# Delta attention by units of two sequences, each unit's preparation placed inside the unit before it

**Profiler page.** One profiled execution on the slowest core, in us unless ns is written; L12 is line 12 of the kernel. 1 busy time (PEld: TensorE's weight loads), 2 busy tenths in 40 slices (PEclk: granted clock), 3 DMA queues, 4 the chain that ended last, 5 costly groups with the idle time before them and its releaser, 6 DMA issues. The chain is left out here.

```text
span 6629.2 us, 96867 instructions
## 1 busy us (share of the span) xinstructions
PE 5475.9 (83%) x35290; PEld 3647.5 (55%) x35290; DVE 2983.2 (45%) x5969; ACT 2371.1 (36%) x5456; POOL 1988.1 (30%) x2799
## 2 busy tenths in 40 slices
PE   5778759986666888888888888888888799989998
PEld 3455444443333666556666556666656545556775
DVE  3354431112223555565555555555556566642112
ACT  3344331112113434444444444444444255531110
POOL 1132110000000555434455533455533443312001
PEclk9888879998787988989988989988889899989999
DMA  3000020000100000000000000000000100004554
GB/s 80 0 0 0 0 78 0 0 0 11 42 4 17 15 11 11 15 15 9 15 15 7 15 15 15 9 15 7 15 15 15 46 4 1 1 18 171 174 174 137
DMA packets 150293, 197.65 MB, mean 30 GB/s; under 512 B 36192, under 2 KB 106336, under 8 KB 147808
## 3 DMA queue, kind: packets, MB, share of 16 engines
q1 hardware_dynamic: 115616, 144.51, 6.8%
q10 hardware_dynamic: 29136, 30.54, 1.4%
q0 software_dynamic: 5120, 16.78, 0.7%
HBM read 154.98 MB, written 36.83 MB: 29 GB/s over the span
## 5 line engine op out<-in xcount | busy, mean ns | idle before, releaser
L1208 POOL TENSOR_TENSOR d_M<-d_M,d_dec 128x512 f32<-128x512 f32 x64 | 100.9, 1605 | 2118.5 <-ACT d_dec L1141 2118.5
L1048 PE MATMUL ps<-d_xT,d_wqkv 128*128 128x512 f32 x1536 | 722.6, 625 | 0.0
L1431 POOL TENSOR_TENSOR d_KQ<-d_KQ,d_dec 128x256 f32<-128x256 f32 x896 | 602.6, 693 | 182.1 <-PE ps L1272 112.9
L1183 DVE SCALAR_TENSOR_TENSOR d_conv<-d_raw,d_cw,d_conv 128x512 f32<-128x512 f32 x576 | 588.2, 1021 | 57.9 <-issue 24.7
L1272 PE MATMUL ps<-d_KQ,d_kS 128*64 128x64 f32 (+1 forms) x5120 | 434.1, 267 | 172.2 <-POOLq L1434 112.0
L1048 PEld LDWEIGHTS ps<-d_xT,d_wqkv 128*128 128x128 f32 x1536 | 305.6, 201 | 379.9 <-issue 376.0
L1272 PEld LDWEIGHTS ps<-d_KQ,d_kS 128*64 128x64 f32 (+1 forms) x5120 | 402.7, 179 | 203.1 <-POOLq L1434 131.9
L1345 DVE TENSOR_TENSOR d_M<-ps,d_maskf 128x256 f32<-128x256 f32 x448 | 189.9, 424 | 513.0 <-PE ps L1272 498.1
L1398 ACT ACTIVATE d_Y<-ps,d_rowm 128x256 f32<-128x256 f32 x256 | 121.8, 479 | 609.6 <-PE ps L1292 609.6
L2323 PE MATMUL ps<-e_xs,e_w 128*112 128x256 f32 x1472 | 321.5, 380 | 0.0
L1432 POOL TENSOR_TENSOR d_kS<-d_kS,d_dec 128x256 f32<-128x256 f32 x448 | 311.5, 695 | 0.0
(11 more groups left out here) (435 smaller groups left out, 10922.5 us busy)
## 6 DMA issues: line engine op xcount, KB each, us to landing
e_w<-in_L_ffn_w SPq DMA_DIRECT2D x46, 896.0 KB, 7.8
e_w<-in_L_ffn_w ACTq DMA_DIRECT2D x23, 896.0 KB, 6.7
d_M<-scratch SPq DMA_DIRECT2D x16, 1024.0 KB, 5.1
e_xr<-rows_in SPq DMA_DIRECT2D x23, 512.0 KB, 3.9
rows_out<-e_rows SPq DMA_DIRECT2D x23, 512.0 KB, 6.3
rows_in<-zero SPq DMA_DIRECT2D x2, 4096.0 KB, 13.8
g_w<-in_L_attn_W SPq DMA_DIRECT2D x2, 2816.0 KB, 19.6
d_wqkv<-in_L_attn_Wq SPq DMA_DIRECT2D x17, 256.0 KB, 3.2
```

Of the source, the lines that this page charges most:

```text
L1048: mm = pe.matmul(ps[:, u % 3, :], wqkv[:, n, k, :], xT[:, k, L * b:L * b + L], start=(k == 0), stop=(k == KD - 1))
L1183: dve.scalar_tensor_tensor(out, raw[:, u % 3, t:t + L], cw[:, n, bass.ds(h, 1), t], out, ALU.mult, ALU.add)
L1431: pool.tensor_tensor(kq2[:, q], kq2[:, q], D1.broadcast_to((P, nblk, w)), ALU.mult)
```

**Starting point.**

| | us |
|---|---|
| median of 3 runs | 6627.66 |
| profiled execution, own time | 6631.02 |
| span of its trace | 6629.2 |
| TensorE busy | 5475.9 (83%) |
| VectorE busy | 2983.2 (45%) |
| ScalarE busy | 2371.1 (36%) |
| GpSimd busy | 1988.1 (30%) |
| mean granted TensorE clock | 0.896 |

**Reference program.**

```python
def step(S, inp):                       # S: 128 x 128 for each sequence and head
    qt, kt, vt, gt, bt = inp
    S = S * jnp.exp(gt)[..., :, None]
    u = (vt - jnp.einsum('bhk,bhkv->bhv', kt, S)) * bt[..., None]
    S = S + kt[..., None] * u[..., None, :]
    ot = jnp.einsum('bhk,bhkv->bhv', qt, S)
    return (S, ot)
...
q = short_conv(hidden_states @ Wq, conv_q_w)      # 4 taps in time, then silu; k and v alike
g = -jnp.exp(A_log) * jax.nn.softplus((hidden_states @ Wfa @ Wfb) + dt_bias)
beta = jax.nn.sigmoid(hidden_states @ Wb)
q, k = l2norm(q) * D ** (-0.5), l2norm(k)
o = kda_scan(q, k, v, g, beta)                    # the scan of step over 512 tokens
o = rmsnorm(o, o_norm_w) * jax.nn.sigmoid(hidden_states @ Wga @ Wgb)
return o.reshape(B, T, H * D) @ Wo
```

**Change tried.** The 64 pairs of head and sequence become 32 units of two sequences. While a unit runs its levels and its state recurrence, the next unit's preparation is issued on the same engines between their steps: one projection in each of six levels, between the next level's pair products and the update of the inverse; its convolution on VectorE after that update; gates, norms and the transposed v around the steps of the recurrence. Tiles that both units use have two halves. The convolution reads the projection from PSUM, and the copies of it on ScalarE go. Four units are laid out in the body of a loop of 7 rounds, with one barrier for each round; one unit is prepared alone ahead of the loop, and four run behind it. The output projection uses 4 PSUM banks instead of 8. The 128-row matrix products of the levels of width 1, 2 and 32 are cut into two halves of 64, as those of width 4 to 16 were. The cut diff:

```diff
-                    def strips(w):
-                        g = P // 2 if 4 <= w <= 16 else P
+                    def strips(w):
+                        g = P // 2 if w <= 32 else P
                         return [slice(n, n + g) for n in range(0, P, g)]
...
+                    def level(u, l, w):                     # TensorE
...     # M x T, and the turned T, for each of two sequences
                         if l < LAST:
-                            pairs(l + 1, LEVELS[l + 1])
+                            pairs(u, l + 1, LEVELS[l + 1])
...
+                        if u < nprep:
+                            project(u, l - 1)
+                        for s in range(NS):
+                            pe.wait_ge(S["l_yc"], 12 * u + NS * (l - 1) + s + 1)
...     # N x Y, which ends the level
+                    for u in range(steps):                  # TensorE
+                        if main:
+                            pairs(u, 0, LEVELS[0])
+                        if prep:
+                            gates(u)
+                        if main:
+                            y0(u)
+                            pairs(u, 1, LEVELS[1])
+                        for l in range(1, LAST + 1):
+                            if main:
+                                level(u, l, LEVELS[l])
+                            elif prep:
+                                project(u, l - 1)
...     # out_gate, recur 0, q_squares, recur 1, k_squares, recur 2 and 3, diagonal
+                        if main:
+                            project_out(u)
+                        if prep:
+                            v_turned(u)
...
+                        for l in range(1, LAST + 1):        # VectorE
+                            if main:
+                                if l < LAST:
+                                    dve.drain()
+                                    mask(u, l + 1, LEVELS[l + 1])
+                                update(u, l, LEVELS[l])
+                            if prep:
+                                convolve(u, l - 1)
...
+                        src, out = ps[:, 4 + J % 2, :], conv[:, J % 3, :]
+                        dve.tensor_scalar(out, src, cw[:, n, bass.ds(head(u), 1), 3], None, ALU.mult)
...
+                        for l in range(3, LAST + 1):        # ScalarE
+                            if main:
+                                level(u, l, LEVELS[l])
+                            if prep:
+                                silu(u, l - 2)
+                        if main:
+                            recur(u, 0)
+                        if prep:
+                            tanh(u)
...     # recur 1, silu 5, recur 2, k_norm, recur 3, v_beta
-        with nc.Fori(0, H) as h:
-            Sp.fresh()
...
+        emit(0, 0, 1, 0)                                    # emit(first head, units, units prepared, ...)
+        with nc.Fori(0, H // 2 - 1) as i:
+            emit(2 * i, SUB, SUB, 1)
+        emit(H - 2, SUB, SUB - 1, 1)
```

More of the change, by code:

```diff
@@ L1011, in delta_attention @@
[L1011 to L1020, removed]
-        with nc.Fori(0, H) as h:
-            Sp.fresh()
-            with nc.Block() as blk:
[L1025 to L1030, removed]
+        e2 = sb("e2", [P, 2, NCU])
@@ new lines, in delta_attention, with second, packed, blocks @@
+        ss = sb("ss", [P, NCU])
+        fac = sb("fac", [P, NCU])
+        KINDS = [(n, s) for n in (1, 0, 2) for s in range(NS)]
+        Q_DONE = 4
+        GT, OG, QS, KS, DG, VT, MISC = 0, 2, 4, 5, 7, 9, 11
+        def second(ap, w):
+            return ap.rearrange("p c (n a r) -> p c n a r", a=2, r=w)[:, :, :, 1, :]
+        def packed(ap, w):
+            return ap.rearrange("p c (n r) -> p c n r", r=w)
+        def blocks(w):
+            return range(0, P, 2 * w)
+        def of(t, s):
+            return t[:, TJ * s:TJ * s + TJ, :].rearrange("p c s -> p (c s)")
@@ new lines, in chunks, with own, tokens, emit @@
+        def chunks(s):
+            return slice(TJ * s, TJ * s + TJ)
+        def own(s):
+            return slice(L * s, L * s + L)
+        def tokens(cc):
+            return slice(P * cc, P * cc + P)
+        def emit(h0, nmain, nprep, k0):
+            steps = max(nmain, nprep)
+            LOADS = [u for u in range(nprep) if (u + k0) % 2 == 0]
+            def head(u):
+                return h0 + (u + k0) // 2
+            def par(u):
+                return (u + k0) % 2
+            def misc(u, m):
+                return ps[:, 6 + (MISC * u + m) % 2, :]
+            def first_token(u, s):
+                return TU * par(u) + L * s
+            S.fresh()
+            with nc.Block() as blk:
@@ new lines, in weights @@
+                    def weights(u):
+                        if u >= 1:
+                            sp.wait_ge(S["p_pad"], 6 * u)
+                            sp.wait_ge(S["p_go"], NS * u)
+                        for n, w in enumerate(("Wfb", "Wgb")):
+                            sp.dma_start(wfg[:, n, :], W["L1_attn_" + w][:, bass.ds(P * head(u), P)]
+                                         ).then_inc(S["p_wt"], 16)
+                        for n, w in ((1, "Wk"), (0, "Wq"), (2, "Wv")):
+                            sp.dma_start(wqkv[:, n], rows(W["L1_attn_" + w])[:, :, bass.ds(P * head(u), P)]
+                                         ).then_inc(S["p_wt"], 16)
@@ L1064, in diagonal, with out_gate @@
[L1064 to L1067, removed]
+                        mm.then_inc(S["p_pad"], 1)
+                    def out_gate(u):
+                        for s in range(NS):
+                            pe.wait_ge(S["p_max"], NS * u + s + 1)
+                            t = first_token(u, s)
+                            pe.matmul(misc(u, OG + s), wfg[:, 1, :], g1T[:, t:t + L], start=True, stop=True
+                                      ).then_inc(S["p_go"], 1)
@@ new lines, in q_squares, with k_squares @@
+                    def q_squares(u):
+                        pe.wait_ge(S["p_th"], NS * u + 1)
+                        pe.wait_ge(S["p_qsq"], NS * u + NS)
+                        for c in range(NCU):
+                            mm = pe.matmul(misc(u, QS)[:, 2 * c:2 * c + 2], qsq[:, tokens(c)], C.ones[:, 0:2],
+                                           start=True, stop=True)
+                        mm.then_inc(S["p_qs"], 1)
+                    def k_squares(u):
+                        for s in range(NS):
+                            pe.wait_ge(S["p_ksq"], NS * u + s + 1)
+                            if s == 0:
+                                pe.wait_ge(S["p_th"], NS * u + NS)
+                            else:
+                                pe.wait_ge(S["p_qc"], u + 1)
+                            pe.matmul(misc(u, KS + s), C.ones[:, :], nsq[:, own(s)], start=True, stop=True
+                                      ).then_inc(S["p_ks"], 1)
@@ L1085, in _ @@
[L1085 to L1104, removed]
@@ new lines, in v_turned @@
+                    def v_turned(u):
+                        for s in range(NS):
+                            pe.wait_ge(S["p_dgm"], NS * u + s + 1)
+                            pe.wait_ge(S["p_silu"], 6 * u + Q_DONE + s + 1)
+                            for c in range(TJ):
+                                mm = pe.transpose(misc(u, VT + s)[:, tokens(c)], vb[:, par(u), tokens(TJ * s + c)],
+                                                  ident[:, :])
+                            mm.then_inc(S["p_vt"], 1)
@@ new lines, in pairs, with y0 @@
+                            mm.then_inc(S["l_pairs"], 1)
+                    def y0(u):
+                        for s in range(NS):
+                            pe.wait_ge(S["l_masked"], 14 * u + s + 1)
+                            if u >= 1:
+                                pe.wait_ge(S["r_yx"], NCU * (u - 1) + 7 + s)
+                            for c in range(TJ):
+                                mm = pe.transpose(ps[:, 2 + s, P * c:P * c + P], M_[:, TJ * s + c, :], ident[:, :])
+                            mm.then_inc(S["l_y"], 1)
@@ L1290, in _ @@
+                    def level(u, l, w):
+                        q = u % 2
+                        for s in range(NS):
+                            pe.wait_ge(S["l_masked"], 14 * u + NS * l + s + 1)
+                            pe.wait_ge(S["l_new"], 14 * u + NS * (l - 1) + s + 1)
+                            for c in range(TJ):
+                                cc, a = TJ * s + c, P * c
                                 if w < 32:
                                     for r in strips(w):
-                                        mm = pe.matmul(ps[r, 4 + b, a + r.start:a + r.stop], M_[r, cc, r],
+                                        mm = pe.matmul(ps[r, 2 + s, a + r.start:a + r.stop], M_[r, cc, r],
@@ L1300, in _ @@
                         if l >= 2:
[L1301 removed]
+                            for s in range(NS):
                                 for c in range(TJ):
[L1303 to L1304 removed]
```

(188 more changed lines are left out.)

711 lines of the change are left out of this document (293 added, 418 removed).

**Forecast.** TensorE bounds the changed stage: its 169.9 us of work a head falls to about 162, a higher clock makes 154, plus 16 idle gives 170, 28 less than now. 6628 - 448 + 45 is about 6230 us, range 6000 to 6560.

**Outcome.** Change in run time: +1.7%.

The changed kernel takes 6746.15 us, the median of 4 runs (6734.02 to 6747.7), against 6627.71 us for the kernel before (4 runs by now). The ratio is 1.0174, with a 95% interval of 1.0154 to 1.0194: it became slower by about 118 us.

A forecast was written before the change was run, and what follows sets the result against it.

The forecast's parts named there:

- The handovers go, TensorE fills its 28 us a head: Where phases of a head hand over: TensorE's idle 28 us a head, 450 us over 16 heads, would be removed.
- 8 us of idle time a unit: In the recurrence and at a unit's start: two sequences hide less of the chain, allowed 8 us a unit, 16 a head.
- The clock rises and gives 8 us a head: TensorE's granted clock, 0.89 before: a steadier load should raise it, worth an estimated 8 us, from about 162 to 154.
- The halves save 8 us a head: Pair products of the three levels that change form: 2.5 instead of 5.1 us each, about 8 us a head saved.
- The lone first preparation gives back 45 us: The first unit's preparation, ahead of the loop, runs alone: about 45 us added to the kernel's time.
- The rival, the convolution slowed by GpSimd: Convolution beside GpSimd's rescaling, multiply-adds 1.72 not 0.80 us, plus recurrence: unit 103 us, kernel about 6,800; slower by over 0.3%: 0.12.

**Why the prediction was wrong.**

The main cause: the next unit's preparation was woven into the recurrence in an order in which ScalarE's key norm and tanh stand ahead of the copies that TensorE waits for. Moving these pieces out of the recurrence, with all work kept, took the changed kernel from 6746 to 6438 us, a ratio of 0.970 to the kernel before. So the order cost 308 us. The overlap itself and the other parts of the change had won about 190 us, and the sum is the measured loss of 118.

The forecast of 6230 us added a unit of two sequences up from 77 us of work on TensorE and 8 us of idle time, 85 in all. Over 30 units it took 102.0: 87.1 us busy and 14.9 idle. With the pieces moved it took 92.0: 82.2 busy and 9.8 idle. So the order accounts for 10 of the 17 us that were missing, half as idle time and half as busy time at a lower clock.

**The handovers go, TensorE fills its 28 us a head.** Right as far as the handovers went, wrong in the sum. TensorE is busy for 85% of the 2,400 us from 2600 us on, 2046.39 us after against 2053.34 before. The waits at barriers and in the preparation came to 10.1 us of half a head, and only the barrier of a round is left of them, 1.4 us a unit. But 6.1 us a unit are new inside the recurrence, 4.5 behind the key norm and 1.6 behind the tanh, and the wait of the pair products for GpSimd stayed, 3.5 us of half a head and 3.8 of a unit.

**8 us of idle time a unit.** This is the step that failed first: it measured 14.9 us, and the reason given was the wrong one. The forecast feared that two sequences hide less of their own chain than four. They do, but it costs little: in the last unit, which prepares nothing, the four steps take 11.68 us at full clock, 2.8 more than half of the recurrence of four sequences, and TensorE is busy for 11.11 of them. What broke the recurrence was an engine's order, for which the forecast had no term. ScalarE is busy for only 40% of a unit, but it takes its work in the order in which it was issued, and 5 us of preparation ahead of a copy of 0.27 us delay everybody behind that copy: it could have started at 2323.00 us and started at 2327.42. The profile before had the price of it: the norm's activations and table loads were there to add up, and the diff had their place.

The Trainium skill's page ScalarE: Activation LUTs, in the section on table sets, says that ln followed by exp needs one table load, since one set has both. Here each has its own, 1.28 us at the Ln and 1.28 us at the Exp, in every unit; by the page's rule the stop would have been 1.28 us shorter, an estimate from the length of one load here.

**The clock rises and gives 8 us a head.** It did not rise: 0.895 against 0.896 over the kernel. The new stops in the recurrence kept it low: 0.77 over the 29 us of the recurrence with the preparation in it, 1.00 in the last unit's recurrence without. With the norm and the gate moved ahead the clock over 30 units was 0.95 against 0.89, and the same matmuls kept TensorE busy for 82.2 us a unit instead of 87.1. That is 9.8 us a head, so the size was about right for a kernel without those stops.

**The halves save 8 us a head.** The pair products' busy time did shrink, from 27.7 to 19.6 us a head, but undoing the halves alone gave back only 4.6 us a head. The price of 5.1 us a level was the mean of four levels, and the first of them had run at a low clock (6.62 us against 3.74 at full clock for as many products); so part of that price belongs to the clock, which has a term of its own. Most of the cut work also lies where GpSimd sets the pace: the first two levels take 18.6 us a unit, of which GpSimd works 16.2. With the three levels back in one piece the kernel took 6721.0 us, 25 less than with the halves. The step that failed here is taking time off an engine in a stretch in which it waits for another.

**The lone first preparation gives back 45 us.** Its size was right, 44 us from the first gate product at 2097.09 us to the first pair products at 2141.28, but it was counted twice: the last unit prepares nothing and takes 59 us from 5300.80 us to the end of its projection at 5360.01, 43 less than the others. Together they are one period, so nothing had to be added to 32 units; this step made the forecast about 45 us too slow, against all the others.

**The rival, the convolution slowed by GpSimd.** The way in which the kernel would end slower came to 103 us for a unit, against the 102.0 measured, but that is a coincidence. Its convolution half did not happen, and its recurrence half came through ScalarE's order. The 576 multiply-adds took 749 ns in the mean, and in one unit 747 to 751 ns, beside GpSimd or not, with one of their inputs now in PSUM; before, with both in SBUF, they took 1.72 us beside it. The Trainium skill's page GPSIMD Engine Reference, in its section Specifications, says that GpSimd contends with VectorE instructions that have two inputs in SBUF, and by this rule the rival had to fall; the trace agrees.

**What still parts 92 us from the 85 us forecast.** With the norm and the gate moved a unit takes 92.0 us, 82.2 busy and 9.8 idle. Of the 5 us of work too much, 1.7 are the halves (2.3 us a unit saved instead of 4), and 2.6 at most the recurrence, which keeps TensorE busy for 11.11 us in the last unit against 8.5 for half of the four sequences before. Issuing each projection one level earlier, tried alone on the changed kernel, gave 3.7 us a unit; the barrier at the border of a round shows 6.3 to 6.7 us every fourth unit, about 1.6 a unit. Whether these add up to the rest was not tried.

**What to carry to other kernels.**

When work for the next unit is woven into the present one, go through each engine's order and ask, at every piece that is put in, which engine waits for the next piece behind it; an engine that is 40% busy can still stop the one that counts. Put long pieces with table loads where the engine shows an idle gap of their length in the trace, and not between the steps of a recurrence. Before pricing a saving on the busiest engine, look at whether it waits for another in that stretch, and whether the row that gives the price ran at full clock.

**What was not expected of the hardware.**

- Behind a wait of 1.61 us TensorE's products ran slower: a pair of 128x128 products took 0.63 us at 2314.71 us, and 0.39 in the last unit's recurrence. The stretch from 2303.70 to 2332.94 us has a granted clock of 0.77, the last unit's recurrence 1.00. With the norm and the gate moved ahead, TensorE's idle time fell by 5.1 us a unit (14.9 to 9.8) and its busy time for the same matmuls by 4.9 (87.1 to 82.2): the low clock cost about as much again as the stops.
- Issuing each projection one level earlier took 120 us off the changed kernel, but only 0.7 us a unit of TensorE's idle time; its busy time fell by 3.2 us a unit, at a clock of 0.93 instead of 0.89.
- Cutting the products of three levels into halves made the kernel 25 us slower, although the pair products took 2.3 us a unit less.
- With the projection read from PSUM the convolution was faster overall: 749 ns for a multiply-add against a mean of 1021 before, while the plain product at its head rose from 665 to 751 ns.
